# Gated delta layer: the two heads of a pair inverted on separate blocks of TensorE, key products and norms moved forward, value taps moved behind the key scores

**Trace summary.** How to read it: one execution, slowest core, us unless ns; L and a number is a source line. 1 busy time by engine, 2 the same in 40 slices (tenths; PEclk the granted TensorE clock), 3 DMA queues, 4 the chain that set the end, 5 groups by cost and what they waited for, 6 DMA issues and landing times. The chain is left out here.

```text
span 310.3 us, 8561 instructions; the slowest of 8 cores (303.2 to 310.3 us)
## 1 busy us (share of the span) xinstructions
PE 278.1 (90%) x3112; PEld 225.6 (73%) x3112; DVE 228.6 (74%) x805; ACT 185.7 (60%) x519; POOL 174.4 (56%) x372
## 2 busy tenths in 40 slices
PE   7895887699999999999997999999998598998882
PEld 6685676488768777886895788778866497887761
DVE  0379678766997898889789968997898338524783
ACT  1441393846776675779578756966774418363533
POOL 7036771878297858776875978487857750000000
PEclk9798899959999999999999999999999959999999
DMA  6358004700354073308404430621001000000001
GB/s 151 111 109 224 13 1 115 229 2 0 89 186 162 3 216 107 113 12 265 159 4 111 165 108 0 210 90 47 2 0 55 16 4 3 0 0 2 0 2 34
DMA packets 20137, 24.20 MB, mean 78 GB/s; under 512 B 1696, under 2 KB 15680, under 8 KB 20096
## 3 DMA queue, kind: packets, MB, share of 16 engines
q1 hardware_dynamic: 19504, 23.47, 25.2%
q10 hardware_dynamic: 592, 0.20, 0.3%
HBM read 23.36 MB, written 0.29 MB: 76 GB/s over the span
## 5 line engine op out<-in xcount | busy, mean ns | idle before, releaser
L1045 DVE SCALAR_TENSOR_TENSOR conv<-bank,taps_w,conv 128x254 f32<-128x254 f32 (+2 forms) x192 | 76.8, 469 | 8.2 <-ACT conv L811 8.0
L469 PE MATMUL bank<-xT,w_in 128*128 128x256 f32 x256 | 66.0, 405 | 3.3 <-issue 1.6
L469 PEld LDWEIGHTS bank<-xT,w_in 128*128 128x128 f32 x256 | 49.2, 202 | 11.4 <-issue 4.5
L408 POOL TENSOR_TENSOR inv<-inv,prod 128x120 f32<-128x120 f32 (+14 forms) x120 | 46.1, 384 | 9.4
L384 POOL TENSOR_TENSOR own<-AT,half_of 32x256 f32<-32x256 f32 x32 | 28.7, 897 | 38.0 <-DVE AT L1090 29.4
L405 POOL TENSOR_TENSOR prod<-rowb,inv 128x120 f32<-128x120 f32 (+14 forms) x120 | 38.4, 320 | 16.8 <-DVE rowb L1108 0.2
L811 ACT ACTIVATE conv<-bank,taps_w 128x256 f32<-128x256 f32 x62 | 25.8, 467 | 19.1 <-PE bank L469 19.1
L654 PE MATMUL bank<-wo,xgT 128*128 128x256 f32 x128 | 30.2, 386 | 2.1 <-ACT xgT L879 2.1
L474 PE MATMUL bank<-w_in,xT 128*128 128x512 f32 x64 | 30.2, 594 | 0.0
L654 PEld LDWEIGHTS bank<-wo,xgT 128*128 128x128 f32 x128 | 23.5, 190 | 6.7 <-ACT xgT L879 3.8
L824 ACT ACTIVATE mixed<-conv 128x512 f32<-128x512 f32 x32 | 20.0, 626 | 9.0 <-DVE conv L1045 9.0
(11 more groups left out here) (201 smaller groups left out, 548.1 us busy)
## 6 DMA issues: line engine op xcount, KB each, us to landing
w_in<-L_attn_W_qkvz SPq DMA_DIRECT2D x16, 512.0 KB, 7.6
w_in<-L_attn_W_qkvz SPq DMA_DIRECT2D x16, 256.0 KB, 5.3
wo<-L_attn_W_out SPq DMA_DIRECT2D x8, 512.0 KB, 4.0
egb<-eg_scratch SPq DMA_DIRECT2D x14, 256.0 KB, 7.9
w2s<-L_ffn_w SPq DMA_DIRECT2D x1, 704.0 KB, 6.4
w1s<-L_ffn_w SPq DMA_DIRECT2D x1, 640.0 KB, 4.8
w3s<-L_ffn_w SPq DMA_DIRECT2D x1, 640.0 KB, 4.9
x_sb<-x SPq DMA_DIRECT2D x1, 256.0 KB, 3.1
```

What stands on the lines that cost most here:

```text
L408: pool.tensor_tensor(inv[:, :, r + 1:BASE], inv[:, :, r + 1:BASE], pr, ALU.subtract).then_inc(inv_step, 1)
L469: last = nc.tensor.matmul(bank[j % 2][:, i * TOK:(i + 1) * TOK], w_in[f.par][:, k, tile_of(j, i), :], xT[:, k, :], start=(k == 0), stop=(k ...
L1045: dve.scalar_tensor_tensor(out=z[:, seqs, s:T], in0=y[:, seqs, 0:T - s], scalar=taps_w[:, TAPS - 1 - s, ch:ch + 1], in1=z[:, seqs, s:T], o ...
```

**Starting point.**

| | before |
|---|---|
| median of 3 runs (lowest, highest) | 310.98 us (310.76, 311.06) |
| the profiled execution: its time, span of its slowest core | 312.01 us, 310.3 us |
| spans of the 8 cores | 303.2 to 310.3 us |
| granted TensorE clock, mean of a core | 0.962 to 0.979 |
| busy: PE, PEld, DVE | 278.1 us (90%), 225.6 us (73%), 228.6 us (74%) |
| busy: ACT, POOL | 185.7 us (60%), 174.4 us (56%) |
| GpSimd, product of 128x256 (V), of 128x128 (blk) | 0.73 us, 0.46 us |
| ScalarE, SiLU of 128x512; copy of 64x512 to U | 0.62 us, 0.59 us |

**Task.**

```python
mixed = causal_conv_silu(concat([q, k, v]), conv_weight)     # 4 taps along time
beta = sigmoid(b_gate)
g = -exp(A_log) * softplus(a + dt_bias)
q = l2norm(q) * K ** (-0.5); k = l2norm(k)                   # 16 key heads, 32 value heads
def step(S, xs):                                             # for each of 128 tokens
    S = S * exp(g_t)
    pred = einsum('bhk,bhkv->bhv', k_t, S)
    delta = (v_t - pred) * beta_t
    S = S + einsum('bhk,bhv->bhkv', k_t, delta)
    return S, einsum('bhk,bhkv->bhv', q_t, S)
x = o * silu(z)
x = x * rsqrt(mean(x * x) + EPS) * (1 + norm_weight)
out = x.reshape(b, t, VALUE_DIM) @ W_out
```

**Patch.**

1. Sequence 1 keeps its key tokens in another order: the four 32-token quarters stand in reverse order on the partitions (keys, values, beta, and so AT, MT, rhs, U, u); within a quarter the order stays. Queries keep their order. The SiLU of keys and values writes sequence 1 through a reversed view (two instructions in place of one), the identity for the norms and for beta gets a second, mirrored copy (`eyes`), and beta's small product for sequence 1 is made quarter by quarter.
2. So the matrix of sequence 1 is joined on other 32x32 or 64x64 blocks than that of sequence 0. The two of a pair go to different partitions of the same columns: X32 and X64 have half the columns, and `x32`, `merge32`, `x64`, `merge64` go back and forth between the blocks of the two. `x64` has 12 products in place of 8, and the others as many as before. The masks of `own_blocks` and the copies of `set_u32`, `set_u64` and `set_t32` are made for one sequence at a time: twice as many, of half the width.
3. Order: on TensorE the key products (`gram(f, 0)`) go ahead of `x16`; on VectorE `key_norms` goes ahead of `set_l16`, and the value taps of channel group 2 from the end of a turn to behind the key scores of the next turn; on ScalarE `silu(2)` moves with them, ahead of `silu(3)`.

The diff, its context cut:

```diff
@@ -61,7 +61,8 @@
         self.bank = [top.enter_context(nc.psum_tensor(f"bank{i}", [P, 512], F32)) for i in range(8)]
-        self.ident = sb("ident", [P, P])
+        self.eyes = sb("eyes", [P, d.NB, P])
+        self.ident = self.eyes[:, 0, :]
         self.w1T, self.w3T = sb("w1T", [P, d.DC, d.F], BF16), sb("w3T", [P, d.DC, d.F], BF16)
@@ -89,7 +90,7 @@
         d.NB, d.T, d.D, d.HV, d.HK, d.F, d.TAPS, d.KH, d.DC, d.TOK, d.FC, d.KD, d.VD, d.FR, d.VH, d.G, d.HB, d.GT, d.STEPS)
-    bank, ident = m.bank, m.ident
+    bank, ident, eyes = m.bank, m.ident, m.eyes
     BASE = 16
@@ -162,8 +163,8 @@
         L16 = sb("L16", [P, HB, Q])
-        X32 = sb("X32", [P, HB, Q])
-        X64 = sb("X64", [P, HB, 2 * Q])
+        X32 = sb("X32", [P, G, Q])
+        X64 = sb("X64", [P, G, 2 * Q])
         in_low = sb("in_low", [P, NQ])
@@ -210,6 +211,35 @@
         def units(mat, n, at=0):
             return mat[:, at:at + HB * n].rearrange("p (h n) -> p h n", n=n)
+        def pairs(mat, n):
+            return mat[:, 0:G * n].rearrange("p (g n) -> p g n", n=n)
+        def of_seq(mat, b):
+            return mat.rearrange("p (g b) t -> p b g t", b=NB)[:, b]
+        def in_rows(cols, b):
+            return cols if b == 0 else cols.rearrange("p (q t) -> p q t", t=Q)[:, ::-1, :]
+        def quarter(q):
+            return slice(q * Q, (q + 1) * Q)
+        STEP32 = ((0, 0, 1), (0, 2, 3), (1, 3, 2), (1, 1, 0))
+        TOP, LOW = slice(0, 2 * Q), slice(2 * Q, T)
+        STEP64 = ((0, TOP, LOW), (1, LOW, TOP))
+        def token_cols(q, b):
+            return quarter(q if b == 0 else NQ - 1 - q)
+        def at_col(q):
+            return q % 2 * Q
         def out_bank(c, n):
@@ -320,7 +350,7 @@
         def _(pool):
-            pool.memset(ident[:], 0.0).then_inc(consts, 1)
+            pool.memset(eyes[:], 0.0).then_inc(consts, 1)
             pool.wait_ge(consts, 1)
@@ -329,6 +359,7 @@
             pool.wait_ge(consts, 2)
+            pool.tensor_copy(eyes[:, 1, :].rearrange("p (q t) -> p q t", t=Q), in_rows(ident[:], 1)).then_inc(consts, 1)
@@ -354,9 +385,11 @@
                     pool.wait_ge(w_done, a.it)
-                pool.tensor_tensor(diag[:], ident[:].rearrange("p (a t) -> p a t", a=1).to_broadcast([P, HB, T]),
-                                   beta[:, a.it].rearrange("p h i b -> p (h i b)").rearrange("p (a t) -> p a t", t=1)
-                                   .to_broadcast([P, HB, T]), ALU.mult).then_inc(diag_done, 1)
+                pool.wait_ge(consts, 3)
+                pool.tensor_tensor(diag[:].rearrange("p (g b) t -> p g b t", b=NB),
+                                   eyes[:].rearrange("p (a b) t -> p a b t", a=1).to_broadcast([P, G, NB, T]),
+                                   beta[:, a.it].rearrange("p h i (b t) -> p (h i) b t", t=1)
+                                   .to_broadcast([P, G, NB, T]), ALU.mult).then_inc(diag_done, 1)
             def scale_w_out(b):
@@ -380,11 +413,13 @@
                 for q in range(NQ):
-                    rows = slice(q * Q, (q + 1) * Q)
-                    last = pool.tensor_tensor(own[rows].rearrange("p h n t -> p h (n t)"), AT[f.par][rows, :, rows],
-                                              half_of[rows].rearrange("p (a n) t -> p a (n t)", a=1).to_broadcast([Q, HB, Q]), ALU.mult)
-                    last.then_inc(own_done, 1)
-                pool.wait_ge(own_done, NQ * (f.it + 1))
+                    rows = quarter(q)
+                    for seq in range(NB):
+                        pool.tensor_tensor(of_seq(own[rows].rearrange("p h n t -> p h (n t)"), seq),
+                                           of_seq(AT[f.par][rows, :, token_cols(q, seq)], seq),
+                                           half_of[rows].rearrange("p (a n) t -> p a (n t)", a=1).to_broadcast([Q, G, Q]),
+                                           ALU.mult).then_inc(own_done, 1)
+                pool.wait_ge(own_done, NQ * NB * (f.it + 1))
                 if f.it >= 1:
@@ -494,7 +529,8 @@
                     cols = slice(kb * T, (kb + 1) * T)
-                    last = nc.tensor.matmul(bank[2 + i][:, cols], mixed[:, 0, cols], mixed[:, i, cols], start=True, stop=True)
+                    last = nc.tensor.matmul(bank[2 + i][:, cols], mixed[:, 0, cols], in_rows(mixed[:, 0, cols], kb % NB) if i == 0 else mixed[:, i, cols],
+                                            start=True, stop=True)
                 last.then_inc((kk_done, kq_done)[i], 1)
             def spread_decays():
@@ -545,7 +581,7 @@
                         rows = slice(q * Q, (q + 1) * Q)
-                        last = nc.tensor.matmul(x_bank(b)[rows, i * BASE:(i + 1) * BASE], AT[b.par][rows, i, rows], T16[rows, i, 0:BASE],
+                        last = nc.tensor.matmul(x_bank(b)[rows, i * BASE:(i + 1) * BASE], AT[b.par][rows, i, token_cols(q, i % NB)], T16[rows, i, 0:BASE],
                                                 start=True, stop=True)
@@ -566,11 +602,11 @@
             def x32(b):
                 pe.wait_ge(t0_set, b.it + 1)
-                for i in range(HB):
-                    for q in (0, 2):
-                        rows, low = slice(q * Q, (q + 1) * Q), slice((q + 1) * Q, (q + 2) * Q)
-                        last = nc.tensor.matmul(x_bank(b)[low, i * Q:(i + 1) * Q], AT[b.par][rows, i, low], T64[rows, i, 0:Q],
-                                                start=True, stop=True)
+                for g in range(G):
+                    for seq, q, l in STEP32:
+                        rows, low, i = quarter(q), quarter(l), g * NB + seq
+                        last = nc.tensor.matmul(x_bank(b)[low, g * Q:(g + 1) * Q], AT[b.par][rows, i, token_cols(l, seq)],
+                                                T64[rows, i, at_col(q):at_col(q) + Q], start=True, stop=True)
                 last.then_inc(x_done, 1)
             def merge32(b):
@@ -579,30 +615,32 @@
                 pe.wait_ge(xm_done, XM * b.it + 2)
-                for i in range(HB):
-                    for q in (0, 2):
-                        rows, low = slice(q * Q, (q + 1) * Q), slice((q + 1) * Q, (q + 2) * Q)
-                        last = nc.tensor.matmul(bank[7][rows, i * Q:(i + 1) * Q], X32[low, i, :], U[b.par][low, i, low],
+                for g in range(G):
+                    for seq, q, l in STEP32:
+                        rows, low, i = quarter(q), quarter(l), g * NB + seq
+                        last = nc.tensor.matmul(bank[7][rows, g * Q:(g + 1) * Q], X32[low, g, :], U[b.par][low, i, low],
                                                 start=True, stop=True)
-            TOP, LOW = slice(0, 2 * Q), slice(2 * Q, T)
             def x64(b):
                 pe.wait_ge(t1_set, b.it + 1)
-                for i in range(HB):
-                    last = nc.tensor.matmul(x_bank(b)[LOW, i * 2 * Q:(i + 1) * 2 * Q], AT[b.par][TOP, i, LOW], T64[TOP, i, :],
-                                            start=True, stop=True)
+                for g in range(G):
+                    i, out = g * NB, x_bank(b)[:, g * 2 * Q:(g + 1) * 2 * Q]
+                    nc.tensor.matmul(out[LOW], AT[b.par][TOP, i, LOW], T64[TOP, i, :], start=True, stop=True)
+                    for q in range(2):
+                        last = nc.tensor.matmul(out[quarter(q)], AT[b.par][LOW, i + 1, token_cols(q, 1)], T64[LOW, i + 1, :],
+                                                start=True, stop=True)
                 last.then_inc(x_done, 1)
             def merge64(b):
                 pe.wait_ge(u1_set, b.it + 1)
-                for i in range(HB):
-                    last = nc.tensor.matmul(bank[7][TOP, i * 2 * Q:(i + 1) * 2 * Q], X64[LOW, i, :], U[b.par][LOW, i, LOW],
-                                            start=True, stop=True)
+                for g in range(G):
+                    for seq, rows, low in STEP64:
+                        last = nc.tensor.matmul(bank[7][rows, g * 2 * Q:(g + 1) * 2 * Q], X64[low, g, :], U[b.par][low, g * NB + seq, low],
+                                                start=True, stop=True)
                 last.then_inc(u_done, 1)
             def solve(b):
@@ -716,11 +754,11 @@
                     return
+                if f is not None and f.it > 0:
+                    gram(f, 0)
                 if b is not None:
                 if f is not None:
-                    if f.it > 0:
-                        gram(f, 0)
                     gram(f, 1)
@@ -787,9 +825,11 @@
             for b in range(NB):
-                for k in range(DC):
-                    last = nc.tensor.matmul(bank[2][:, b * HV:(b + 1) * HV], xT[:, k, b * T:(b + 1) * T],
-                                            wba[:, k, 0:HV], start=(k == 0), stop=(k == DC - 1))
+                for q in range(1 if b == 0 else NQ):
+                    rows, cols = (slice(0, P), slice(0, T)) if b == 0 else (quarter(NQ - 1 - q), slice(T + q * Q, T + (q + 1) * Q))
+                    for k in range(DC):
```

(46 more changed lines are left out.)

**Predicted.** The prediction took a loop through GpSimd and VectorE, and TensorE, to bind the step. Likeliest 0.6 us a step, about 4 us over seven steps, plus the prologue: 311.0 - 4.2 + 0.5 = 307.3 us, range 302.0 to 311.8.

**After the run.** New time over old: 1.0371, so slower.

The changed kernel takes 321.46 us (median of 4 runs, 320.71 to 325.13) where the kernel before takes 310.87 us on the same chip: 3.7% slower, ratio 1.0371 with a 95% interval of 1.0289 to 1.0452. The profiled execution has a span of 319.9 us on its slowest core.

A forecast was written before the change was run, and what follows sets the result against it.

The forecast's parts named there:

- The taps leave the loop: Loop through GpSimd and VectorE: 2.37 us of value taps leave it; net of dearer masks, it wins about 1.3 us a step.
- a second limit: TensorE, its rows nearly without a gap through the step: smaller products were to save 1.65 us a step.
- The wait of the key norms: VectorE: key norms must wait for a key product that TensorE reaches after its last projection of the step; no size given.
- The projection waits 0.9 us for the taps: TensorE: the next-but-one projection needs the bank of the later-ending taps, and was expected to wait 0.9 us.
- The transposes behind them: The 32-wide transposes behind the moved taps were expected to pass 0.5 us on.
- x64 saves 0.45 us: TensorE: x64, a 64-wide product of 1.14 us, should save 0.45 us a step despite more instructions.
- merge64 saves 0.55 us: TensorE: merge64, a 64-wide product of 1.14 us, should save 0.55 us a step.
- The 32-wide products 0.33 us each: TensorE: x32 and merge32, spread over four blocks, should save about 0.33 us each a step.
- Eight masks cost GpSimd 1.0 us more: GpSimd's loop: eight half-size masks in place of four cost 1.0 us more, each over half the time.
- The balance of 0.6 us a step: Whole step: gains and waits balanced, it shrinks by 0.2 to 1.2 us, likeliest 0.6 us.
- the 0.5 us for the prologue: Prologue: the mirrored identity and extra small products cost about 0.5 us once.
- The rival, 313 us: Taps delay projection and transposes 2 us a step, not 1.4; small operations lengthen GpSimd's loop beyond the gain; slower: 0.25.

**Why the prediction was wrong: the loop through GpSimd was not the only one that set the step.**

The change was forecast to bring the kernel to 307.3 us; it took 321.46 us, 10.6 us more than before. The main cause is the new place of the value taps, and close behind it the order of the products in x64: putting back the one took 1.00 us off a step, which had grown by 1.44 us, regrouping the other 0.78 us, and both together 1.25 us. With the taps alone put back the kernel took 316.56 us, with x64 alone grouped by shape 315.50 us, with both 313.04 us, beside 310 us for the kernel before.

- **The taps leave the loop: this step failed.** The prediction said that GpSimd waits for the key scores, that the taps (2.37 us) stand between V, the last product of GpSimd's part of the inverse, and those scores, and so that the loop through GpSimd gains about 1.3 us when they leave. It named TensorE as a second limit, but gave that side a gain too. In the kernel before, V wasn't the last thing that VectorE needed: it turned V at 163.88, right after V's end at 163.84 and as its own gating of the read-out ended, at 163.90. Two chains ended together, and the second doesn't go through GpSimd: TensorE's products, the gating, VectorE's work behind it, the turning of the scaled output, and TensorE again. In this chain the taps come between two uses by TensorE wherever they stand, and in the old place they covered the time that TensorE needed for its projection (1.88 us) and the key product (1.05 us). In the new place V lay ready 4.1 us early, and the key norms waited 1.32 us. From one gating to the turning of the next output the step went from 10.42 to 11.64 us, which is 1.22 of the 1.44 us that a step lost. With the taps alone put back this stretch took 10.64 us, and the step 28.79 us in place of 29.79.
- **The wait of the key norms was named, but had no price.** At 1.32 us a step it was the largest single loss. It can't be had back by moving the key product alone: with that product ahead of the projection the norms no longer waited, yet the step only fell to 29.20 us, as VectorE then waited 0.76 us for the 16-wide product.
- **The projection waits 0.9 us for the taps: right, 0.94 us.** The transposes behind them, forecast to pass on 0.5 us, started 1.95 us after the copies that they read had ended, before 0.41 us. The prediction set these losses off against a gain that didn't come.
- **x64 saves 0.45 us: wrong in sign.** It took 0.88 us more, 2.02 us for 24 records, since it went from 64x64 to 64x32 and back for every head. Grouped by shape it took 1.24 us, and the step 0.78 us less. Even so it isn't under the 1.14 us of before: 8 products in 16 records became 12 in 24, and the two groups ran one behind the other, 0.68 us for the four products of the one sequence and 0.64 us for the eight of the other. The Trainium skill, TensorEngine Tiling (Array Packing), Key Properties, says that changing the tiling mode, not just the tile, drains TensorE; the 0.78 us between alternating and grouped agrees with it.
- **merge64 saves 0.55 us: right but for the size, 0.46 us. The 32-wide products 0.33 us each: 0.24 us.** Merge64's saving counts, and of merge32's 0.21 us: with x64's 0.88 us more, the stretch from the turning of the output to the gating went from 17.93 to 18.15 us. Behind x32 TensorE waits for the scaled output, 0.66 us where it waited 0.43, so that saving is lost. With the blocks alone and the old order, the kernel took 316.87 us against 310.40.
- **Eight masks cost GpSimd 1.0 us more: too much, and in the changed kernel without effect.** Without a collision they take 3.66 us, four took 3.10; in the same collision 4.55 to 4.65 us, four took 4.04. They counted where V ended last: with the blocks alone (in every step of two cores, where it took 29.1 us, and in some of the others), and with the taps and x64 repaired, where VectorE waited 0.44 us for V.
- **The balance of 0.6 us a step, and the 0.5 us for the prologue.** The 0.6 us was chosen between the terms and isn't their sum; a step lost 1.44 us. The prologue's cost isn't seen: the first `own` started at 23.35 us, before at 24.6 us (medians over the cores).
- **The rival, 313 us:** it said that the taps would hold up the projection and the transposes by 2 us a step and that the doubled small operations would lengthen GpSimd's loop by more than the order frees. It had the sign, but the projection waited 0.94 us, and GpSimd was idle 4.0 us ahead of its masks. The main loss, the wait of the key norms, was in neither sum.
- **The last turn and what follows were left out.** There no `diag` stands between the masks and the inversion, and the inversion starts with VectorE's row copies, which the taps and transposes now push back: GpSimd waits 1.77 us for them on core 5, and from the start of its masks (`own`) to that of V it takes 20.9 us in place of 18.8. From the start of the last V to the end it takes 65.1 us, before 62.7; with the order alone 62.8 and with the blocks alone 64.4, so most of this comes with the blocks. There the granted clock was lower: in the second 10 us from the start of the last V it was 1.00 on all cores of the kernel before and 0.76 to 0.83 on all cores of the changed one. On core 4 the transposes of the scaled output behind x64 took 1.80 us, not 1.09, and merge64 1.12 us where it took 0.68 in the steps. The stretches of core 4; the column behind POOL is the granted clock, first the kernel before and then the changed one:

```profile
252.70:262.70 10.00, 9.33 (x141) 8.18 (x140) 6.96 (x10) 7.27 (x14) 0.00 (x0) 1.00 0.01 2
```

```profile
265.05:275.05 10.00, 8.59 (x129) 6.78 (x115) 6.62 (x10) 6.33 (x15) 0.00 (x0) 0.83 0.01 2
```

TensorE's busy share was lower in the second, 8.59 of 10 us against 9.33, and it had waited 1.41 us for a transpose just ahead of x64, where it waited 0.57 us before. Why the clock fell wasn't isolated.

What stays open: the last 0.9% with both repairs. GpSimd's longer loop is part of it by the trace (0.19 us a step); the disturbed steps of 29.4 to 31.3 us are another, and what disturbs them isn't known.

**What to carry to other kernels.**

When an engine idles ahead of an instruction, look for every chain that passes through the instruction which releases it, and compare their ends: if two end within a tenth of a microsecond, as here, shortening one gives nothing, and work that looks like a delay of one may be what covers the other. Before an operation is moved out of a place, ask what the engine will wait for there instead, and give that wait a price from the rows of the engine that it waits for. Group small products by tile shape, and count a saving only where no wait follows it.

**What the runs showed of the hardware.**

- Changing between 64x64 and 64x32 products seven times in place of once cost 0.78 us (2.02 us alternating, 1.24 us grouped), 0.13 us for each of the six changes more.
- VectorE and GpSimd held each other up for most of an instruction, and the second to start paid the more. VectorE's 128x1024 multiplication of two SBUF operands took 1.22 us beside GpSimd's small masks (4.04 us for four, 3.10 without a collision) and 1.34 us ahead of its `diag`, but 2.81 us when `diag` (1.90 us) started 0.16 us earlier; `diag` took 2.88 us when it started 0.2 us behind the multiplication. In the kernel before, a small GpSimd operation that started behind VectorE's scan (2.28 us) took 2.15 us, its neighbours 0.23. The Trainium skill, SBUF — State Buffer, Who interferes with whom, says that a VectorE instruction with two SBUF inputs contends with a GpSimd instruction that reads SBUF, and that the order of issue decides who blocks; these rows agree. So 0.4 us between the starts of the two instructions decided which of them paid, and with that 1.5 us a step of VectorE's time (2.81 against 1.34 us). The same new order cost 14.4 us over five steps on the old blocks and 4.3 us on the new ones (149.1 less 144.8); that this collision makes up the whole difference wasn't tried.
